# Edge features of a graph layer: segmented scans on columns, or row chains of scalar_tensor_tensor

## The chip, the cores and the metric

The kernel runs on one core of one Trainium2 chip. The metric is device time in microseconds; the time of a kernel is the median of its runs.

## What is computed

Two graph layers on 12500 nodes (256 features) and 200000 edges (96 features), the edges sorted by their target node `dst`. The first layer, the one that matters here, sums and maximizes the edge features over each node's incoming edges and feeds both to an MLP; the second is a two-layer graph attention.

```python
def _L0_gnn_ref(x, edge_attr, u, W1, b1, W2, b2, edge_index, batch):
    col = edge_index[1]                       # dst, sorted
    out1 = jax.ops.segment_sum(edge_attr, col, num_segments=n)
    cnt = jax.ops.segment_sum(jnp.ones((E, 1)), col, num_segments=n)
    out2 = jax.ops.segment_max(edge_attr, col, num_segments=n)
    out2 = jnp.where(cnt > 0, out2, 0)
    out3 = out1 / jnp.maximum(cnt, 1.0)
    h = jnp.concatenate([x, out1, out2, out3, u[batch]], axis=1)
    h = jax.nn.relu(h @ W1 + b1) @ W2 + b2
    return h + x
...
h = relu(layernorm(x));  x = x + _L0_gnn_ref(h, edge_attr_96, ...)
h = relu(layernorm(x));  x = x + _L1_gnn_ref(h, ...)     # attention, twice
```

## The kernel before

The kernel is a row of stages, each a block of programs for the engines with a barrier behind it (`stage`): `setup`, `structure` (counts edges per node and loads the edge indices), `masks`, `edge_scan`, `node_mlp`, then per attention layer `open_layer`, `attention` and `close_layer`. Nothing of one stage starts before the barrier of the one before, except what an engine's queue still has in flight.

`edge_scan` computes, for every edge, the sum and the maximum over the edges of the same target up to and including it; these two running rows of 96 go to the HBM tensor `rows` (one row of 192 numbers an edge). `node_mlp` later fetches the row of each node's last edge. The edges, padded to 200704, lie transposed: features on 96 partitions, edges along the free dimension. There are 49 groups (NG) of 4096 edges, double buffered, each in 8 chunks of 512.

- SyncE loads a group of the transposed edges (`ea`, from `ea_t`) and of the marks `keep_sum` (1 where an edge has the same target as the one before; `structure` makes them from two loads of the targets, `nat` and `nat_prev`), and stores a finished group of rows.
- TensorE spreads a chunk's marks over 96 partitions (`pK`) and, a chunk later, transposes the finished chunk back to rows (`pR`).
- ScalarE makes the maximum's start marks (`start`) and copies the transposed rows to `out_rows`.
- VectorE runs two `tensor_tensor_scan` a chunk (L1009: sum, L1011: maximum); the state goes on from one chunk to the next through the last column of `run`.

Semaphores alone set the order; the loop over groups is written out at both ends and runs in turns of two in the middle (`steps`).

Of the kernel before, what the change touches and what calls it, by code (L numbers as in the profile page):

```python
# [6 lines left out]
F32 = mybir.dt.float32  # L7
# [6 lines left out]
P = 128  # L14
# [52 lines left out]
def structure(nc, s, io, dr, keep):  # L67

    NT, NP, NI, KT, NB, ET, EP = s.NT, s.NP, s.NI, s.KT, s.NB, s.ET, s.EP
    EW = EP // P  # L70
    JB = 14
    with stage(nc, "structure") as (c, sem):
        sb = lambda n, sh, dt=F32: c.enter_context(nc.sbuf_tensor(n, sh, dt))
        nat = sb("nat", [P, EW], I32)
        nat_prev = sb("nat_prev", [P, EW], I32)
        keep_sum = sb("keep_sum", [P, EW], BF16)
# [37 lines left out]
        loaded, masks, lasts, iotas = sem("loaded"), sem("masks"), sem("lasts"), sem("iotas")  # L114
# [4 lines left out]
        t_in, t_out, stored = sem("t_in"), sem("t_out"), sem("stored")  # L119
# [77 lines left out]
        def _(v):  # L197
# [678 lines left out]
def edge_scan(nc, s, io, dr):  # L876

    GT = 32
    GE = GT * P
    CH = 512
    NC = GE // CH
    NG = s.ET // GT
    PT = 2
    with stage(nc, "edge_scan") as (c, sem):
        sb = lambda n, sh, dt=F32: c.enter_context(nc.sbuf_tensor(n, sh, dt))
        ea = sb("ea", [EF, 2, GE])
        run = sb("run", [EF, 2, 2, GE])  # L890
        out = sb("out_rows", [P, 2, GT, 2 * EF])
        keeps = sb("keeps", [1, 2, GE], BF16)
        start = sb("start", [EF, 4, CH])
        ones = sb("ones_ef", [1, EF], BF16)
        ident = c.enter_context(nc.sbuf_tensor("ident_ef", [P, P], F32))
        ident_i = c.enter_context(nc.sbuf_tensor("ident_efi", [P, P], I32))
        pK = [c.enter_context(nc.psum_tensor(f"pK{i}", [EF, CH], F32)) for i in range(4)]
        pR = [c.enter_context(nc.psum_tensor(f"pR{i}", [P, PT, 2 * EF], F32)) for i in range(4)]
        ea_in = [sem("ea_in0"), sem("ea_in1")]
        stored = [sem("rows_stored0"), sem("rows_stored1")]  # L900
        setup, masked, scanned, turned = sem("setup"), sem("masked"), sem("scanned"), sem("turned")
        start_ready, copied, summed = sem("start_ready"), sem("copied"), sem("summed")
        passed = sem("passed")
        block = c.enter_context(nc.Block())
        loop_end = 2 + max(0, (NG - 2 - 2) // 2) * 2
        RPC = CH // P // PT

        @block.sync
        def _(sp):
            def load(at):  # L910
                sp.dma_start(ea[:, at.par, :], io["ea_t"][:, bass.ds(at.n * GE, GE)]).then_inc(ea_in[at.par], 16)
                sp.dma_start(keeps[:, at.par, :], dr["keep_sum"].rearrange("(g e) -> g e", e=GE)
                             [bass.ds(at.n, 1), :]).then_inc(ea_in[at.par], 16)

            def step(at, n):
                if n is None or n + 2 < NG:
                    sp.wait_ge(scanned, at.n * NC + (NC + 2))
                    load(at.plus(2))
                sp.wait_ge(copied, at.n * (NC * RPC) + (NC * RPC + 4))
                sp.dma_start(dr["rows"].rearrange("(g k p) f -> g p k f", p=P, k=GT)[bass.ds(at.n, 1), :, :, :]  # L920
                             .rearrange("o p k f -> (o p) k f"), out[:, at.par, :, :]).then_inc(stored[at.par], 16)

            load(At(0, 0))
            load(At(0, 1))
            steps(sp, 0, 2, loop_end, NG, step)
            sp.wait_ge(stored[0], 16 * ((NG + 1) // 2))
            sp.wait_ge(stored[1], 16 * (NG // 2))

        @block.gpsimd
        def _(g):  # L930
            g.memset(ones[:, :], 1.0).then_inc(setup, 1)
            g.iota(ident_i[:, :], pattern=[[1, P]], base=0, channel_multiplier=-1).then_inc(setup, 1)
            g.wait_ge(setup, 2)

        @block.tensor
        def _(pe):
            def turn_rows(at, i):
                pe.wait_ge(scanned, at.n * NC + (i + 3))
                pe.sem_inc(passed, 1)
                for r in range(RPC):  # L940
                    pe.wait_ge(copied, at.n * (NC * RPC) + (i * RPC + r + 1))
                    pe.sem_inc(passed, 1)
                    for k in range(PT):
                        e0 = i * CH + (r * PT + k) * P
                        for m in range(2):
                            mm = pe.transpose(pR[(i * RPC + r) % 4][:, k, m * EF:(m + 1) * EF],  # L946
                                              run[:, at.par, m, e0:e0 + P], ident[0:EF, 0:EF])
                    mm.then_inc(turned, 1)

            def mask(at, i):  # L950

                if i == 0:
                    pe.wait_ge(ea_in[at.par], at.half * 32 + 32)
                pe.matmul(pK[i % 4][:, :], ones[:, :], keeps[:, at.par, i * CH:(i + 1) * CH],  # L954
                          start=True, stop=True).then_inc(masked, 1)

            def step(at, n):
                for i in range(NC):
                    pe.wait_ge(scanned, at.n * NC + i)
                    pe.sem_inc(passed, 1)  # L960
                    if i + 1 < NC:
                        mask(at, i + 1)
                    elif n is None or n + 1 < NG:
                        mask(at.plus(1), 0)
                    if n != 0 or i:
                        turn_rows(at.plus(-1) if i == 0 else at, (i - 1) % NC)

            pe.wait_ge(setup, 3)
            pe.sem_inc(turned, 2 * NC * RPC)
            mask(At(0, 0), 0)  # L970
            steps(pe, 0, 2, loop_end, NG, step)
            turn_rows(At(0, NG - 1), NC - 1)

        @block.scalar
        def _(a):
            def start_of(at, i):
                a.wait_ge(masked, at.n * NC + (i + 1))
                a.activation(start[:, i % 4, :], pK[i % 4][:, :], ACT.Copy, bias=-BIG, scale=BIG).then_inc(start_ready, 1)  # L978

            def step(at, n):  # L980
                for i in range(NC):
                    if i + 2 < NC:
                        start_of(at, i + 2)
                    elif n is None or n + 1 < NG:
                        start_of(at.plus(1), i + 2 - NC)
                    for q in range(i * RPC, (i + 1) * RPC):
                        a.wait_ge(turned, at.n * (NC * RPC) + (q + 1 + 2 * NC * RPC))
                        if q == 0 and (n is None or n >= 2):
                            a.wait_ge(stored[at.par], at.half * 16)
                        a.activation(out[:, at.par, q * PT:(q + 1) * PT, :], pR[q % 4][:, :, :],  # L990
                                     ACT.Copy).then_inc(copied, 1)

            start_of(At(0, 0), 0)
            start_of(At(0, 0), 1)
            a.sem_inc(copied, 4)
            steps(a, 0, 2, loop_end, NG, step)

        @block.vector
        def _(v):
            def step(at, n):  # L1000
                for i in range(NC):
                    cols = slice(i * CH, (i + 1) * CH)
                    v.wait_ge(start_ready, at.n * NC + (i + 1))
                    if i == 0:
                        v.wait_ge(ea_in[at.par], at.half * 32 + 32)
                    v.wait_ge(turned, at.n * (NC * RPC) + ((i + 1) * RPC))
                    v.wait_ge(scanned, at.n * NC + (i + 2))
# [5 lines left out]

            v.memset(run[:, 1, :, GE - 1:GE], 0.0).then_inc(summed, 1)
            v.wait_ge(setup, 2)
            v.tensor_scalar(ident[:, :], ident_i[:, :], 0.0, None, ALU.is_equal).then_inc(setup, 1)
            v.wait_ge(summed, 1)
            v.sem_inc(scanned, 2)
            steps(v, 0, 2, loop_end, NG, step)
# [691 lines left out]
```

## Time and profile before

| | us |
|---|---|
| median of 3 runs (8688.39 to 8706.22) | 8690.19 |
| the profiled execution | 8696.11 |
| its span in the trace | 8694.4 |
| VectorE busy in the span | 4616.7 |
| TensorE busy in the span | 5968.0 |

The trace holds one profiled execution. Its own time stands 5.9 us above the median of the runs. All places in the trace are us from the span's start.

### The profile page before, as it was taken

The numbers are of one execution on the slowest core, as the hardware profiler recorded it, in microseconds if no ns is written. First come the engines' busy times: TensorE is split into PE (matmuls) and PEld (weight loads), VectorE is DVE, ScalarE is ACT, GpSimd is POOL, SyncE is SP. The second block draws the span as 40 slices with busy tenths as digits, with TensorE's granted clock in tenths as the row PEclk, the third lists the DMA queues.
The fourth block names the chain that finished last, engine by engine and source line by source line (L and its number), as shares of the span: only waits on it lengthen the run. The fifth ranks groups of instructions, "written<-read, shape, count | busy, mean of one in ns | idle before, by whom it ended". The sixth has DMA issues, their size and how long they took to land. (4 is left out here: it accounts for less than half of the span.)

```text
span 8694.4 us, 131231 instructions
## 1 busy us (share of the span) xinstructions
PE 5968.0 (69%) x27189; PEld 4279.9 (49%) x27190; DVE 4616.7 (53%) x11852; ACT 3556.4 (41%) x9725; POOL 3699.3 (43%) x4023
## 2 busy tenths in 40 slices
PE   0488887999998566666666666666666666666661
PEld 0255556888887344444444444444444444444440
DVE  6799993333332455555555555654444444444448
ACT  3266661112121355455554555443343333343330
POOL 5000000000000565566665665445665555556556
PEclk9655558999999677777787777656777777777775
DMA  1488872111110333333333333332333333333336
GB/s 46 136 239 239 236 233 65 33 34 33 34 33 27 83 93 92 91 93 94 91 93 91 92 93 92 72 83 80 86 87 86 84 85 85 84 85 86 85 85 183
DMA packets 553877, 835.44 MB, mean 96 GB/s; under 512 B 121704, under 2 KB 426799, under 8 KB 549071
## 3 DMA queue, kind: packets, MB, share of 16 engines
q0 software_dynamic: 168832, 459.31, 19.3%
q1 hardware_dynamic: 384994, 375.55, 15.1%
q8 instruction: 21, 0.34, 0.0%
q14 instruction: 30, 0.25, 0.0%
HBM read 620.21 MB, written 212.60 MB: 96 GB/s over the span
## 5 line engine op out<-in xcount | busy, mean ns | idle before, releaser
L534 POOL DMA_INDIRECT rows<-table_d,idx x3328 | 3155.1, 948 | 2159.8 <-issue 864.4
L585 PE MATMUL pG<-rows,onehot 128*128 128x264 f32 (+1 forms) x6656 | 2488.6, 521 | 89.1 <-issue 51.6
L798 DVE TENSOR_TENSOR acc<-acc,pG 128x264 f32 (+1 forms) x3328 | 1402.6, 421 | 1117.0 <-PE pG L585 541.6
L585 PEld LDWEIGHTS pG<-rows,onehot 128*128 128x128 f32 x6656 | 1598.9, 256 | 507.4 <-issue 115.0
L693 ACT ACTIVATE rows<-rows 128x64 f32<-128x64 f32 (+1 forms) x4576 | 1320.4, 377 | 26.0 <-issue 18.8
L660 ACT ACTIVATE onehot<-pQ 128x512 f32<-128x512 f32 x832 | 459.4, 590 | 1271.3 <-PE pQ L552 753.1
L1151 POOL COPY idx_agg<-k_end 128x2 int32 (+1 forms) x49 | 9.0, 184 | 2219.5 <-DVE feat L1311 1214.1
L946 PE MATMUL pR<-ident_ef,run 96*128 96x96 f32 x3136 | 593.2, 370 | 160.9 <-DVE run L1011 160.6
L946 PEld LDWEIGHTS pR<-ident_ef,run 96*128 96x128 f32 x3136 | 489.5, 224 | 347.7 <-issue 347.7
L552 PE MATMUL pQ<-k_nrow,drow 128*128 128x128 bf16 x3328 | 364.1, 275 | 425.9 <-issue 425.9
L668 ACT ACTIVATE onehotT<-pQ 128x512 bf16<-128x512 f32 x832 | 464.9, 595 | 310.6 <-PE pQ L562 156.5
L552 PEld LDWEIGHTS pQ<-k_nrow,drow 128*128 128x128 bf16 x3328 | 297.6, 127 | 510.7 <-issue 487.1
L990 ACT ACTIVATE out_rows<-pR 128x384 f32<-128x384 f32 x784 | 385.4, 492 | 328.6 <-PE pR L946 272.2
L562 PE MATMUL pQ<-drow,k_nrow 128*128 128x512 bf16 x832 | 344.0, 465 | 253.2 <-ACT onehot L660 110.7
L1009 DVE TENSOR_TENSOR_SCAN run<-pK,run,ea 96x512 f32<-96x512 f32 x392 | 501.3, 1279 | 27.8 <-ACT start L978 10.1
L1011 DVE TENSOR_TENSOR_SCAN run<-start,run,ea 96x512 f32<-96x512 f32 x392 | 492.3, 1256 | 0.0
L1226 ACT ACTIVATE hid<-pM1a,b 128x256 f32<-128x256 f32 x196 | 93.0, 474 | 914.1 <-PE pM1a L1183 914.1
L600 PE MATMUL pS<-k_ident,z 128*64 128x128 f32 (+1 forms) x208 | 72.6, 349 | 464.6 <-DVE z L724 366.4
L781 DVE TENSOR_TENSOR rows<-rows,pA 128x1024 f32<-128x1024 f32 x312 | 377.8, 1211 | 0.0
L1215 PE MATMUL pM<-w,hid 128*128 128x256 f32 x1568 | 346.5, 379 | 0.0
L978 ACT ACTIVATE start<-pK 96x512 f32<-96x512 f32 x392 | 232.5, 594 | 264.1 <-PE pK L954 227.2
L741 DVE COPY lrow<-R 1x4 f32<-1x4 f32 (+1 forms) x208 | 33.0, 158 | 564.0 <-remote 316.1
(269 smaller groups left out, 7945.4 us busy)
## 6 DMA issues: line engine op xcount, KB each, us to landing
rows_d<-out_rows SPq DMA_DIRECT2D x49, 3072.0 KB
ea<-in_ea_t SPq DMA_DIRECT2D x49, 1536.0 KB
rows<-table_d,idx POOLq DMA_INDIRECT x3328
hrow_cl<-table_d SPq DMA_DIRECT2D x196, 128.0 KB
tab<-tab_d SPq DMA_DIRECT2D x520, 40.0 KB
table_d<-g_rows SPq DMA_DIRECT2D x49, 260.0 KB
table_d<-grow_cl SPq DMA_DIRECT2D x98, 128.5 KB
x_rows<-in_x SPq DMA_DIRECT2D x49, 256.0 KB
```

The lines of the kernel that those rows point to most:

```text
L534: g.indirect_dma_start(out=rows[:, par, k, 0:XF + H], out_offset=None, in_=table, in_offset=bass.IndirectOffsetOnAxis(ap=idx[:, par, k:k + ...
L552: mm = pe.matmul(pQ[q % 2][:, k - q * QT, :], drow[:, par, k, :], keep["nrow"][:, :], start=True, stop=True, skip_group_check=True)
L585: pe.matmul(pG[k % 4][:, 0:W], onehot[:, par, k, :], rows[:, par, k, :], start=True, stop=True).then_inc(aggregated, 1)
L660: a.activation(onehot[:, par, q * QT:(q + 1) * QT, :].rearrange("p k e -> p (k e)"), pQ[q % 2][:, :, :].rearrange("p k e -> p (k e)"), ACT ...
L668: a.activation(onehotT[:, q * QT:(q + 1) * QT, :].rearrange("p k e -> p (k e)"), pQ[q % 2][:, :, :].rearrange("p k e -> p (k e)"), ACT.Rel ...
L693: ins = a.activation(at, at, ACT.Copy, scale=rows[:, par, k, XF + h:XF + h + 1])
L781: v.tensor_tensor(part, part, by, ALU.mult).then_inc(weighed_dve, 1)
L798: v.tensor_tensor(at, at, pG[k % 4][:, 0:W], ALU.add).then_inc(added, 1)
L946: mm = pe.transpose(pR[(i * RPC + r) % 4][:, k, m * EF:(m + 1) * EF], run[:, at.par, m, e0:e0 + P], ident[0:EF, 0:EF])
L990: a.activation(out[:, at.par, q * PT:(q + 1) * PT, :], pR[q % 4][:, :, :], ACT.Copy).then_inc(copied, 1)
L1009: v.tensor_tensor_scan(run[:, at.par, 0, cols], pK[i % 4][:, :], ea[:, at.par, cols], run[:, src, 0, lastc:lastc + 1], ALU.mult, ALU.add)
L1011: v.tensor_tensor_scan(run[:, at.par, 1, cols], start[:, i % 4, :], ea[:, at.par, cols], run[:, src, 1, lastc:lastc + 1], ALU.add, ALU.max ...
```

## The change

The edge stage is written anew as `edge_chains`. The edges stay in rows (a new host layout `ea`, not transposed): each of the 128 partitions takes a run of 1568 consecutive edges, with the 96 features along the free dimension. VectorE goes through the run edge by edge with two `scalar_tensor_tensor` each: sum = before x same + edge, and maximum = max(before + cut, edge), where `same` (1 or 0) and `cut` (0 or -1e30) are per-partition scalars, one column for each step. The results are already rows, so the masks on TensorE, the scaling and copying on ScalarE and the transposes go. There are again 49 groups, of 32 steps on 128 partitions, with three buffers; SyncE loads, ScalarE's queue stores.

A run that begins in the middle of a node's edges lacks what the runs before it have summed. This is mended at the end: each partition's first node that starts inside the run (`head`) is found, the carries from run to run are made with two scans over 128 columns (between two transposes), one row of each run is fetched from `rows` by an indirect DMA, corrected and stored back by another.

`nat`, `nat_prev` and the comparison move from `structure` into the new stage; `keep_sum` in HBM is gone.

```diff
@@ structure
         def _(sp):
             sp.dma_start(last_i[:, :], io["dst"].rearrange("(t e) -> t e", e=P)[:, P - 1:P]
                          .rearrange("t e -> e t"), allow_slow_non_contiguous=True).then_inc(lasts, 16)
-            sp.dma_start(nat[:, :], io["dst"].rearrange("(p e) -> p e", p=P)).then_inc(loaded, 16)
-            sp.dma_start(nat_prev[:, :], io["dst_prev"].rearrange("(p e) -> p e", p=P)).then_inc(loaded, 16)
-            sp.wait_ge(masks, 1)
-            sp.dma_start(dr["keep_sum"].rearrange("(p e) -> p e", p=P), keep_sum[:, :]).then_inc(stored, 16)
-            sp.wait_ge(stored, 16)
...
-            v.wait_ge(loaded, 32)
             v.wait_ge(iotas, 1)
-            v.tensor_tensor(keep_sum[:, :], nat[:, :], nat_prev[:, :], ALU.is_equal).then_inc(masks, 1)
@@ edge stage
-def edge_scan(nc, s, io, dr):
+def edge_chains(nc, s, io, dr, keep):
+
+    EW = s.EP // P
+    G = next(g for g in range(32, 0, -1) if EW % g == 0)
+    NG = EW // G
+    BUFS = 3
...
+        ea = sb("ea", [P, BUFS, G, EF])
+        run = sb("run", [P, BUFS, G, 2, EF])
...
+        LAST = (NG - 1) % BUFS
+        eav = io["ea"].rearrange("(p e) f -> p e f", p=P)
+        runv = dr["rows"].rearrange("(p e) f -> p e f", p=P)
 
         @block.sync
         def _(sp):
+            sp.dma_start(nat[:, :], io["dst"].rearrange("(p e) -> p e", p=P)).then_inc(nat_in, 16)
+            sp.dma_start(nat_prev[:, :], io["dst_prev"].rearrange("(p e) -> p e", p=P)).then_inc(nat_in, 16)
+            for g in range(NG):
+                if g >= BUFS:
+                    sp.wait_ge(chained, 2 * G * (g - BUFS + 1))
+                sp.dma_start(ea[:, g % BUFS, :, :], eav[:, g * G:(g + 1) * G, :]).then_inc(ea_in[g % BUFS], 16)
+
+        @block.scalar
+        def _(a):
+            for g in range(NG):
+                a.wait_ge(chained, 2 * G * (g + 1))
+                a.dma_start(runv[:, g * G:(g + 1) * G, :],
+                            run[:, g % BUFS, :, :, :].rearrange("p e m f -> p e (m f)")).then_inc(stored[g % BUFS], 16)
+            for i in range(BUFS):
+                a.wait_ge(stored[i], 16 * len(range(i, NG, BUFS)))
 
         @block.gpsimd
         def _(g):
+            g.iota(count_i[:, :], pattern=[[1, EW]], base=0, channel_multiplier=0).then_inc(counted, 1)
+            g.iota(first_i[:, :], pattern=[[0, 1]], base=-1, channel_multiplier=EW).then_inc(counted, 1)
+            g.wait_ge(heads, 1)
+            for i in range(BUFS):
+                g.wait_ge(stored[i], 16 * len(range(i, NG, BUFS)))
+            g.indirect_dma_start(out=fix[:, :, :].rearrange("p m f -> p (m f)"), out_offset=None, in_=dr["rows"],
+                                 in_offset=bass.IndirectOffsetOnAxis(ap=head_i[:, 0:1], axis=0)).then_inc(fix_in, 16)
+            g.wait_ge(fixed, 2)
+            g.indirect_dma_start(out=dr["rows"], out_offset=bass.IndirectOffsetOnAxis(ap=head_i[:, 0:1], axis=0),
+                                 in_=fix[:, :, :].rearrange("p m f -> p (m f)"), in_offset=None).then_inc(fix_out, 16)
+            g.wait_ge(fix_out, 16)
 
         @block.tensor
         def _(pe):
...
         @block.vector
         def _(v):
+            v.memset(begin[:, 0, :], 0.0).then_inc(masked, 1)
+            v.memset(begin[:, 1, :], -BIG).then_inc(masked, 1)
+            v.wait_ge(nat_in, 32)
+            v.tensor_tensor(same[:, :], nat[:, :], nat_prev[:, :], ALU.is_equal).then_inc(masked, 1)
+            v.wait_ge(masked, 3)
+            v.tensor_scalar(cut[:, :], same[:, :], -1.0, BIG, ALU.add, ALU.mult).then_inc(masked, 1)
+            v.wait_ge(masked, 4)
+
+            for e in range(EW):
+                g, k = e // G, e % G
+                if k == 0:
+                    v.wait_ge(ea_in[g % BUFS], 16 * (g // BUFS + 1))
+                    if g >= BUFS:
+                        v.wait_ge(stored[g % BUFS], 16 * (g // BUFS))
+                for m, (by, op0, op1) in enumerate(((same, ALU.mult, ALU.add), (cut, ALU.add, ALU.max))):
+                    before = begin[:, m, :] if e == 0 else run[:, (e - 1) // G % BUFS, (e - 1) % G, m, :]
+                    if e:
+                        v.wait_ge(chained, 2 * e + m - 1)
+                    v.scalar_tensor_tensor(out=run[:, g % BUFS, k, m, :], in0=before, scalar=by[:, e:e + 1],
+                                           in1=ea[:, g % BUFS, k, :], op0=op0, op1=op1).then_inc(chained, 1)
+
...
+            v.tensor_tensor_scan(carryT[:, 0, 1:P + 1], flagT[:, 0, :], endT[:, 0, :], carryT[:, 0, 0:1],
+                                 ALU.mult, ALU.add).then_inc(carried, 1)
+            v.tensor_tensor_scan(carryT[:, 1, 1:P + 1], flagT[:, 1, :], endT[:, 1, :], carryT[:, 1, 0:1],
+                                 ALU.add, ALU.max).then_inc(carried, 1)
...
+            v.wait_ge(fix_in, 16)
+            v.scalar_tensor_tensor(out=fix[:, 0, :], in0=carry[:, 0, :], scalar=same[:, 0:1], in1=fix[:, 0, :],
+                                   op0=ALU.mult, op1=ALU.add).then_inc(fixed, 1)
+            v.scalar_tensor_tensor(out=fix[:, 1, :], in0=carry[:, 1, :], scalar=cut[:, 0:1], in1=fix[:, 1, :],
+                                   op0=ALU.add, op1=ALU.max).then_inc(fixed, 1)
+            v.wait_ge(fixed, 2)
```

How the instructions stand on VectorE where the edge stage begins. Before: the memset and the identity, and then the scans of a chunk in pairs (the order names a scan by its kind of operands, SCALAR_TENSOR_TENSOR; `run` is the running result, `pK` and `start` the marks).

```order
L998 UNCONDITIONAL_BRANCH
L1014 MEMSET run 96x2
L1016 TENSOR_SCALAR ident_ef<-ident_efi 128x128
L1009 SCALAR_TENSOR_TENSOR run<-pK,run,ea 96x512
L1011 SCALAR_TENSOR_TENSOR run<-start,run,ea 96x512
```

Now: the two masks over all steps (`same_e`, `cut_e`), and then the first steps of the chains, written out without a loop.

```order
L950 UNCONDITIONAL_BRANCH
L952 MEMSET begin_e 128x96
L953 MEMSET begin_e 128x96
L955 TENSOR_TENSOR same_e<-nat,nat_prev 128x1568
L957 TENSOR_SCALAR cut_e<-same_e 128x1568
L970 SCALAR_TENSOR_TENSOR run<-begin_e,same_e,ea 128x96
L970 SCALAR_TENSOR_TENSOR run<-begin_e,cut_e,ea 128x96
L970 SCALAR_TENSOR_TENSOR run<-run,same_e,ea 128x96
L970 SCALAR_TENSOR_TENSOR run<-run,cut_e,ea 128x96
```

The comparison of `nat` with `nat_prev` has come here from the structure stage, and the pair of L970 then stands 1568 times in a row, 96 columns on 128 partitions each, in place of 392 pairs of 512 columns on 96.

On GpSimd the edge stage made two small tiles before; the stage behind it began with the fetch of the nodes' rows (`agg_rows`).

```order
L929 UNCONDITIONAL_BRANCH
L931 MEMSET ones_ef 1x96
L932 IOTA ident_efi 128x128
L49 UNCONDITIONAL_BRANCH
L51 ISA
L1144 UNCONDITIONAL_BRANCH
L1151 COPY idx_agg<-k_end 128x2
```

Now the fetch and the store of the heads' rows (`fix_e`) stand ahead of that barrier.

```order
L922 UNCONDITIONAL_BRANCH
L924 IOTA count_i 128x1568
L925 IOTA first_i 128x1
L929 DMA fix_e<-rows_d,head_i 128x192
L932 DMA rows_d<-fix_e,head_i 200704x192
L49 UNCONDITIONAL_BRANCH
L51 ISA
L1139 UNCONDITIONAL_BRANCH
L1146 COPY idx_agg<-k_end 128x2
```

Two indirect DMAs have been added, the first behind all stores of the stage, the second behind the first and two VectorE instructions; the barrier waits for the second.

## Rows read from the trace of the kernel before

**Rows 1.** The page's first part: busy us (share of span) xinstructions of each engine.

```profile
PE 5968.0 (69%) x27189; PEld 4279.9 (49%) x27190; DVE 4616.7 (53%) x11852; ACT 3556.4 (41%) x9725; POOL 3699.3 (43%) x4023
```

**Rows 2.** Windows: edge stage, start of the MLP, MLP; busy us, clock, DMA share.

```profile
core 0: us, PE busy (x) PEld busy (x) DVE busy (x) ACT busy (x) POOL busy (x), PEclk, DMA share, GB/s
...
400.00:1300.00 900.00, 757.13 (x3248) 504.47 (x3246) 885.31 (x722) 568.40 (x1082) 0.00 (x0) 0.50 0.80 236
...
1400.00:2700.00 1300.00, 1237.26 (x5910) 1068.99 (x5909) 416.10 (x1408) 262.47 (x619) 94.38 (x135) 1.00 0.11 33
1340.00:1370.00 30.00, 13.56 (x50) 11.68 (x51) 11.41 (x34) 3.52 (x6) 2.11 (x3) 0.54 0.40 94
```

**Rows 3.** Groups by line, 322 to 1328 us: the scans; busy us, mean ns.

```profile
L1009 DVE TENSOR_TENSOR_SCAN run<-pK,run,ea 96x512 f32<-96x512 f32 x392 | 501.3, 1279 | 27.8 <-ACT start L978 10.1
L1011 DVE TENSOR_TENSOR_SCAN run<-start,run,ea 96x512 f32<-96x512 f32 x392 | 492.3, 1256 | 0.0
```

**Rows 4.** Timeline of the edge stage, start and end: start us, us, instruction.

```profile
322.27 0.32 SPq L911 DMA_DIRECT2D ea<-in_ea_t  x1
...
332.96 1.28 DVE L1009 TENSOR_TENSOR_SCAN run<-pK,run,ea 96x512 f32<-96x512 f32 x1 [10.07 <-ACT start L978]
...
1312.14 1.25 DVE L1011 TENSOR_TENSOR_SCAN run<-start,run,ea 96x512 f32<-96x512 f32 x1
...
1315.76 0.37 SPq L920 DMA_DIRECT2D rows_d<-out_rows  x1
1328.08 0.18 POOL L1151 COPY idx_agg<-k_end 128x2 int32<-128x2 int32 x1 [1005.45 <-POOLq L52]
```

**Rows 5.** Instructions of line 1580: duration ns min/median/max, first and last start.

```profile
L1580 DVE SCALAR_TENSOR_TENSOR t_cl<-acc,ga_cl,xrow_cl x98: 471/940/1023, 8525.5 to 8690.2; 128x256 f32<-128x256 f32 x98
```

**Rows 6.** Timeline of VectorE in the attention stage.

```profile
8039.77 0.34 DVE L763 SCALAR_TENSOR_TENSOR mx<-tab,pS,m 16x128 f32<-16x128 f32 x1
8040.04 0.42 DVE L798 TENSOR_TENSOR acc<-acc,pG 128x258 f32 x1
8040.38 0.27 DVE L767 TENSOR_TENSOR zm<-pS,mx 16x128 f32<-16x128 f32 x1
```

**Rows 7.** Timeline of VectorE in the MLP stage.

```profile
1358.23 0.69 DVE L1317 TENSOR_TENSOR res<-x_rows,h_rows 128x512 f32<-128x512 f32 x1 [0.34 <-ACT h_rows L1236]
1358.96 0.72 DVE L1319 TENSOR_TENSOR res<-res,b 128x512 f32<-128x512 f32 x1
```

**Rows 8.** Windows with one transfer each: first load, stores, w1h, w1e.

```profile
324.00:336.00 12.00, 1.80 (x5) 0.75 (x6) 2.91 (x3) 1.56 (x3) 0.00 (x0) 0.50 0.99 226
503.00:510.00 7.00, 5.86 (x27) 3.81 (x26) 6.89 (x6) 4.36 (x9) 0.00 (x0) 0.50 1.09 371
...
1331.00:1333.00 2.00, 0.00 (x0) 0.00 (x0) 0.00 (x0) 0.00 (x0) 1.18 (x3) 0.50 1.05 416
1333.30:1337.30 4.00, 0.00 (x0) 0.00 (x0) 0.00 (x0) 0.00 (x0) 0.99 (x2) 0.50 1.03 234
```

**Rows 9.** DMA issues: count and KB each.

```profile
rows_d<-out_rows SPq DMA_DIRECT2D x49, 3072.0 KB
ea<-in_ea_t SPq DMA_DIRECT2D x49, 1536.0 KB
```

**Rows 10.** Timeline of VectorE at the start of the structure stage.

```profile
10.29 0.96 DVE L200 CAST last_f<-last_i 1x1568 f32<-1x1568 int32 x1 [8.44 <-DMA last_i<-in_dst]
...
13.97 1.79 DVE L204 TENSOR_TENSOR keep_sum<-nat,nat_prev 128x1568 bf16<-128x1568 int32 x1 [2.71 <-DMA nat_prev<-in_dst_prev]
15.68 0.20 DVE L205 CAST node<-node_i 128x98 f32<-128x98 int32 x1
```

**Rows 11.** Timeline: the last indirect loads of two kinds, and their readers.

```profile
165.02 0.94 POOL L148 DMA_INDIRECT rows<-in_dst,full_i  x1 [0.30 <-issue]
167.93 2.03 DVE L237 TENSOR_TENSOR le<-rows,node 128x1792 f32<-128x1792 int32 x1 [15.71 <-DMA rows<-in_dst,full_i]
...
232.51 0.95 POOL L156 DMA_INDIRECT k_S<-in_src,icol_i  x1 [0.30 <-issue]
240.28 1.03 DVE L311 CAST d<-k_D 128x1664 f32<-128x1664 int32 x1 [55.62 <-PEq L52]
```

More of the change, by code:

```diff
@@ L113, in structure @@
         pp = [c.enter_context(nc.psum_tensor(f"pa{i}", [P, 512], F32)) for i in range(2)]
-        loaded, masks, lasts, iotas = sem("loaded"), sem("masks"), sem("lasts"), sem("iotas")
+        lasts, iotas = sem("lasts"), sem("iotas")
         vec, pool_, bc, bc_used = sem("vec"), sem("pool_"), sem("bc"), sem("bc_used")
@@ L118, in structure @@
         last_ready, counted_dve, counted_act = sem("last_ready"), sem("counted_dve"), sem("counted_act")
-        t_in, t_out, stored = sem("t_in"), sem("t_out"), sem("stored")
+        t_in, t_out = sem("t_in"), sem("t_out")
         block = c.enter_context(nc.Block())
@@ L873, in steps @@
         step(At(0, n, per), n)
-def edge_scan(nc, s, io, dr):
[L881 to L887, printed above, removed]
-        sb = lambda n, sh, dt=F32: c.enter_context(nc.sbuf_tensor(n, sh, dt))
[L889 to L903, printed above, removed]
@@ new lines, in edge_chains @@
+def edge_chains(nc, s, io, dr, keep):
[3 more added lines that the diff above has]
+    BUFS = 3
+    with stage(nc, "edge_chains") as (c, sem):
+        sb = lambda n, sh, dt=F32: c.enter_context(nc.sbuf_tensor(n, sh, dt))
+        ea = sb("ea", [P, BUFS, G, EF])
+        run = sb("run", [P, BUFS, G, 2, EF])
+        begin = sb("begin_e", [P, 2, EF])
+        nat = sb("nat", [P, EW], I32)
+        nat_prev = sb("nat_prev", [P, EW], I32)
+        same = sb("same_e", [P, EW])
+        cut = sb("cut_e", [P, EW])
+        count_i = sb("count_i", [P, EW], I32)
+        place = sb("place_e", [P, EW])
+        first_i = sb("first_i", [P, 1], I32)
+        head = sb("head", [P, 1])
+        head_i = sb("head_i", [P, 1], I32)
+        whole = sb("whole", [P, 2])
+        wide = sb("wide", [P, 2, EF])
+        endT = sb("end_T", [EF, 2, P])
+        flagT = sb("flag_T", [EF, 2, P])
+        carryT = sb("carry_T", [EF, 2, P + 1])
+        carry = sb("carry_e", [P, 2, EF])
+        fix = sb("fix_e", [P, 2, EF])
+        pE = c.enter_context(nc.psum_tensor("pE", [EF, 4, P], F32))
+        pC = c.enter_context(nc.psum_tensor("pC", [P, 2, EF], F32))
+        ea_in = [sem(f"ea_in{i}") for i in range(BUFS)]
+        stored = [sem(f"run_stored{i}") for i in range(BUFS)]
+        nat_in, counted, masked, chained = sem("nat_in"), sem("counted"), sem("masked"), sem("chained")
+        heads, turned, carried, back, fixed = sem("heads"), sem("turned"), sem("carried"), sem("back"), sem("fixed")
+        fix_in, fix_out = sem("fix_in"), sem("fix_out")
@@ L935, in _ @@
+            g.wait_ge(fix_out, 16)
         @block.tensor
         def _(pe):
[L937 to L996, printed above, removed]
@@ new lines, in _ @@
+            pe.wait_ge(heads, 2)
+            for m in range(2):
+                pe.matmul(pE[:, m, :], wide[:, m, :], keep["ident"][:, :], start=True, stop=True, skip_group_check=True)
+            pe.wait_ge(chained, 2 * EW)
+            for m in range(2):
+                mm = pe.transpose(pE[:, 2 + m, :], run[:, LAST, G - 1, m, :], keep["ident"][:, :])
+            mm.then_inc(turned, 1)
+            pe.wait_ge(carried, 3)
+            for m in range(2):
+                mm = pe.transpose(pC[:, m, :], carryT[:, m, 0:P], keep["ident"][0:EF, 0:EF])
@@ L998, in _ @@
+            mm.then_inc(back, 1)
         @block.vector
         def _(v):
[L1000 to L1007, printed above, removed]
-                    src, lastc = (at.par, i * CH - 1) if i else (1 - at.par, GE - 1)
-                    v.tensor_tensor_scan(run[:, at.par, 0, cols], pK[i % 4][:, :], ea[:, at.par, cols],
-                                         run[:, src, 0, lastc:lastc + 1], ALU.mult, ALU.add)
-                    v.tensor_tensor_scan(run[:, at.par, 1, cols], start[:, i % 4, :], ea[:, at.par, cols],
-                                         run[:, src, 1, lastc:lastc + 1], ALU.add, ALU.max).then_inc(scanned, 1)
@@ L1014, in _ @@
[L1014 to L1019, printed above, removed]
-            v.wait_ge(scanned, NG * NC + 2)
+            v.memset(begin[:, 0, :], 0.0).then_inc(masked, 1)
+            v.memset(begin[:, 1, :], -BIG).then_inc(masked, 1)
+            v.wait_ge(nat_in, 32)
@@ new lines, in _ @@
+            v.wait_ge(counted, 2)
+            v.scalar_tensor_tensor(out=place[:, 1:EW], in0=same[:, 1:EW], scalar=float(EW), in1=count_i[:, 1:EW],
+                                   op0=ALU.mult, op1=ALU.add).then_inc(masked, 1)
+            v.wait_ge(masked, 5)
+            v.memset(place[:, 0:1], float(EW)).then_inc(masked, 1)
+            v.wait_ge(masked, 6)
+            v.tensor_reduce(head[:, :], place[:, :], AX.X, ALU.min).then_inc(masked, 1)
+            v.wait_ge(masked, 7)
+            v.tensor_scalar(whole[:, 0:1], head[:, :], float(EW), None, ALU.is_ge).then_inc(masked, 1)
@@ new lines, in _ @@
+            v.scalar_tensor_tensor(out=head[:, :], in0=head[:, :], scalar=float(EW), in1=first_i[:, :],
+                                   op0=ALU.min, op1=ALU.add).then_inc(masked, 1)
+            v.wait_ge(masked, 9)
+            v.tensor_copy(head_i[:, :], head[:, :]).then_inc(heads, 1)
+            v.tensor_tensor(whole[:, 0:1], whole[:, 0:1], same[:, 0:1], ALU.mult).then_inc(masked, 1)
+            v.wait_ge(masked, 10)
+            v.tensor_scalar(whole[:, 1:2], whole[:, 0:1], -1.0, BIG, ALU.add, ALU.mult).then_inc(masked, 1)
@@ new lines, in _ @@
+            v.wait_ge(masked, 11)
+            for m in range(2):
+                v.tensor_copy(wide[:, m, :], whole[:, m:m + 1].to_broadcast([P, EF])).then_inc(masked, 1)
+            v.wait_ge(masked, 13)
+            v.sem_inc(heads, 1)
+            v.memset(carryT[:, 0, 0:1], 0.0).then_inc(masked, 1)
+            v.memset(carryT[:, 1, 0:1], -BIG).then_inc(masked, 1)
+            v.wait_ge(turned, 1)
+            v.tensor_copy(flagT[:, :, :], pE[:, 0:2, :]).then_inc(carried, 1)
+            v.tensor_copy(endT[:, :, :], pE[:, 2:4, :]).then_inc(masked, 1)
```

39 lines of the change are left out of this document (9 added, 30 removed).

## Prediction, made before the changed kernel was run

> **What bounds the kernel now.** I read the page first, then the windows, to find the stage. No engine is the bound of the whole run [rows 1]; it is a row of stages with barriers between them, so the change is worth what its own stage gives. From 400 to 1300 us the edge stage runs: VectorE is busy for 885.31 of 900 us, TensorE for 757.13 at a granted clock of 0.50 (1.2 GHz), the DMA engines for 0.80 of the time at 236 GB/s, GpSimd not at all [rows 2]. So VectorE sets the pace and the rest waits for it. The groups by line show with what: 392 sum scans of 1279 ns and 392 maximum scans of 1256 ns [rows 3], 993.6 us of records. The timeline gives the stage's three parts [rows 4]: 10.7 us from the first load's issue (322.27) to the first scan (332.96); 980.4 us to the end of the last scan (1312.14 + 1.25 = 1313.4); 14.7 us in which the last rows are turned and stored and the barrier passes (next stage at 1328.08). Transposes, masks and copies on TensorE and ScalarE lie beside the scans; removing them is worth nothing by itself.
>
> **The structure stage.** The two loads of nat, the comparison and its store go. There VectorE ends its cast of last_f at 10.29 + 0.96 = 11.25, waits for nat_prev until 13.97, compares for 1.79, and only then goes on, at 15.68 [rows 10]. Its next casts can now start at about 11.3: 4.3 us sooner. GpSimd's row of indirect loads, which fills the rest of that stage, hangs on the counts that follow and moves up with them. **-4.3 us**; if something else there ends last, 0.
>
> **The chain.** In place of 784 scans come 2 x 1568 = 3136 scalar_tensor_tensor of 128 x 96, each with a per-partition scalar from SBUF. No such shape is in the trace; the nearest row is L1580, the same operation with the same kind of scalar on 128 x 256, which takes 471 ns at its shortest [rows 5] (its median of 940 has GpSimd working beside it, and GpSimd is idle in the edge stage). A column costs (2.03 - 0.69) / (1792 - 512) = 1.05 ns by two plain tensor_tensor rows [rows 7, 11]. So 96 columns take 471 - 160 x 1.05 = about 304 ns.
>
> What counts is not the duration but the distance between starts. L763, a scalar_tensor_tensor of 0.34 us, started at 8039.77 and its neighbour L798 at 8040.04, 0.07 us before it was over; that one lasts 0.42 us and L767 came at 8040.38, 0.08 before its end [rows 6]. L767 waits for the result of L763, two instructions back, and lost nothing. That is the pattern here: the sum and the maximum alternate, and each waits for the instruction two before it. The wait itself costs little: L1319 waits for L1317 and starts 0.04 us after its end [rows 7]. Two distances must cover 304 + 40 = 344 ns, so the wait allows 172 ns or more; the engine's own 304 - 75 = **229 ns** is longer and holds. 3136 x 0.229 = 718 us. The first instruction of each of 49 groups has one or two waits more; I put 0.1 us on each, 5 us. **723 us in place of 980.4: -257.4.** Ends: below, about 191 ns, where the transfers take over (next part); above, 304 + 40 = 344 ns, if each had to wait for its neighbour in full. I take 229, since all neighbours in [rows 6] overlap, the waiting one too.
>
> The chain is 3136 instructions in a straight line where there was a loop, and these must be fetched; no row shows such a stretch. I take 0, because the page's other straight stretches show no wait for it, and hold a few tens of us possible.
>
> The Trainium skill speaks against this chain. "VectorE: DVE Perf Modes", section "The DRAIN you can't avoid", says that the next operation does not start until the pipe has emptied, and that chaining does not avoid it; it advises fewer, larger operations. By it the distance would be the whole duration, which is rival D below (8671 us). The trace does not agree, by the 0.07 and 0.08 us of overlap in [rows 6].
>
> **The transfers.** Per group a load of 1.57 MB and a store of 3.15 MB, as before: 49 x 1536 KB = 77.1 MB in, 49 x 3072 KB = 154.1 MB out [rows 9]. The chain wants a group every 14.8 us, 320 GB/s. Alone, the stores ran at 371 GB/s, the loads of the transposed edges only at 226, with the DMA engines full both times [rows 8]. If the loads stay that slow, 341 + 415 = 756 us are needed and the transfers pass the chain. But these loads write 96 partitions. In the next stage w1h, to 128 partitions, ran at 416 GB/s, and right after it w1e, to 96, at 234, though both have pieces of 4 KB [rows 8]. So I put the slow rate down to the 96 partitions; the new loads fill 128. At 416 and 371 the transfers need 185 + 415 = 600 us, 83% of the chain's time, and with three buffers each load and store has two groups of room. They are hidden; the cover is gone below 191 ns an instruction.
>
> [...]
>
> **Start of the stage.** Now nat and nat_prev (1.6 MB) come ahead of the first edges (1.6 MB): 3.2 MB at 416 GB/s is 7.7 us, and about 2.4 from issue to landing beside the data (the first 1.57 MB of before took 9.4 us, 7.0 of it at 226 GB/s [rows 4, 8]). The two mask operations on 128 x 1568 (some 2.9 us) fit between. About 10 us against 10.7: 0.
>
> **End of the stage.** Before: 14.7 us. Now the last store is issued with the last instruction: 3.15 MB at 371 GB/s and 2.4, 10.9 us; VectorE's search for the heads and the scans of the carries on TensorE and VectorE, some 25 small instructions, lie beside it. Behind it, in a row: an indirect load of 128 rows (0.95 to issue, 1.97 until its reader starts [rows 11]), two small VectorE instructions (0.6), an indirect store (0.95), and from there to the next stage 6.8 us, as after the last k_S load (232.51 + 0.95 to 240.28 [rows 11]). 10.9 + 11.3 = 22.2: **+7.5 us** (+3 if the indirect store ends like a plain one, +11 if it is slow).
>
> **The next stage's clock.** TensorE now comes to the MLP from idleness, not from transposes. In 1340 to 1370 us it worked 13.56 us at a mean clock of 0.54, then at 1.00 (2.4 GHz) [rows 2]. If it starts at the upper level, up to 7 us are saved; if at the lower, nothing changes, as the MLP's own work raised it here. I take 0.
>
> **Sum.** -4.3 - 257.4 + 7.5 = -254 us. The profiled execution took 8696.1 us (span 8694.4), 5.9 above the median of 8690.2; the difference is taken from both: 8442 profiled, **8436 us** as a median. About 0.2% (17 us) is what a measurement of this kernel can tell from no change.
>
> **The rivals.**
> - A, as above: VectorE sets the pace at 224 to 234 ns: 8420 to 8455 us. Chance 0.62.
> - B, the transfers set it, a little: the loads stay at 226 GB/s (756 us, from 5.5 us after the barrier, ending 764 us after it against 745 for the chain's store: +19), or the mixture runs at before's 236 / 0.80 = 295 GB/s (784 us, +47): 8455 to 8483 us, with some spill to 8520. For it: loads and stores now run side by side from two queues. Against it: the 128 partitions. 0.13.
> - C, the scalar costs less than L1580 says, and the transfers at their best rates bound it: 601 us, ending at 609: 8300 us, or anywhere up to 8420. 0.08.
> - D, no overlap: each starts when its neighbour has ended, 304 ns, 953 + 5 us: 8436 + 235 = 8671, a hair faster than now. For it: such a close alternation of waits is in no row. Against it: L767. 0.07.
> - E, slower: the 24 KB pieces of the stores run like the 16 KB pieces of the loads, so that all 231 MB move at 226 GB/s: 1023 us, ending at 1031, +286: 8722 us. It decides below 233 GB/s, where the transfers take 991 us. For it: the stores that ran at 371 GB/s had pieces of 768 B; the only pieces above 4 KB in bulk were the slow ones. Against it: w1e was slow with 4 KB pieces. 0.06.
> - F, fetching the straight code or something at the end costs a few tens of us: 8455 to 8500. 0.04.
>
> **Numbers.** The forecast is A's. The range 8300 to 8520 takes in A, B, C and F (0.87, less a little of B and F that lies above); D and E lie outside. A's own range is 8420 to 8455. Faster by over 0.2%: A, B, C, F and half of D, 0.90. Within 0.2%: the other half of D and some of E, 0.05. Slower: 0.05.
>
> **What would show it.** In the profile after: the new instructions at about 304 ns each and 14.7 us from one group's start to the next (A); gaps before a group's first instruction that end with an edge load or a store (B, E); distances equal to the duration (D). DMA share in the stage near 0.83 at about 315 GB/s. The first instruction of the chain about 4 us earlier on the clock than the first scan now, its last near 1052 us, the next stage near 1074. Counting in the structure stage from 16 us on in place of 20. The prediction is wrong if the pointer scalar, the wait two back, or the store's long pieces cost other than their nearest rows say.

## The result, and the profile after

The changed kernel takes 8443.47 us (median of 8 runs, 8428.42 to 8461.59), the kernel before 8699.35 (8 runs, 8688.39 to 8723.21): ratio 0.9704, 95% interval 0.9689 to 0.9718. The profiled execution took 8431.43 us, its span is 8429.7; that is 264.7 less than the span of before, where 254 were forecast; the medians differ by 255.9.

The first part of the page, as in [rows 1]: TensorE has 846 us less to do and VectorE 244.

```profile
PE 5122.0 (61%) x23669; PEld 3709.2 (44%) x23670; DVE 4373.0 (52%) x14224; ACT 2933.5 (35%) x8549; POOL 3696.7 (44%) x4025
```

Windows of the changed kernel: the chain; the MLP stage from 12 to 42 us after its start, which answers to the 1340 to 1370 of [rows 2], and the 30 us behind that; the first loads.

```profile
core 0: us, PE busy (x) PEld busy (x) DVE busy (x) ACT busy (x) POOL busy (x), PEclk, DMA share, GB/s
400.00:1000.00 600.00, 0.00 (x0) 0.00 (x0) 599.73 (x2618) 0.00 (x0) 0.00 (x0) 0.50 0.80 322
1076.65:1106.65 30.00, 14.86 (x53) 12.74 (x54) 11.39 (x34) 3.52 (x6) 2.11 (x3) 0.55 0.34 87
1106.65:1136.65 30.00, 30.00 (x145) 26.43 (x145) 8.66 (x30) 6.97 (x17) 2.29 (x4) 1.00 0.08 25
327.00:332.00 5.00, 0.00 (x0) 0.00 (x0) 4.03 (x17) 0.00 (x0) 0.00 (x0) 0.50 1.02 433
```

In the first row VectorE is busy without a break, all others but the DMA engines are idle, and those are at 0.80: 2618 instructions in 600 us are 229 ns each. The groups by line (from 310 to 1080 us), which answer to the scans of [rows 3]:

```profile
L970 DVE SCALAR_TENSOR_TENSOR run<-run,cut_e,ea 128x96 f32<-128x96 f32 x1567 | 480.8, 307 | 0.0
L970 DVE SCALAR_TENSOR_TENSOR run<-run,same_e,ea 128x96 f32<-128x96 f32 x1567 | 480.7, 307 | 0.3 <-DVE run L970 0.3
```

They add up to 961.5 us of records in 719 us of time, since each starts before its neighbour is over, and before them VectorE idled 0.3 us in all. The timeline of the structure stage, and of the edge stage's start and end, to be held against [rows 4] and [rows 10]:

```profile
10.06 0.96 DVE L191 CAST last_f<-last_i 1x1568 f32<-1x1568 int32 x1 [8.20 <-DMA last_i<-in_dst]
11.17 0.21 DVE L194 CAST node<-node_i 128x98 f32<-128x98 int32 x1
...
318.27 0.37 SPq L906 DMA_DIRECT2D nat<-in_dst  x1
...
328.46 0.32 DVE L970 SCALAR_TENSOR_TENSOR run<-begin_e,same_e,ea 128x96 f32<-128x96 f32 x1 [0.97 <-DMA ea<-in_ea]
328.70 0.31 DVE L970 SCALAR_TENSOR_TENSOR run<-begin_e,cut_e,ea 128x96 f32<-128x96 f32 x1
328.93 0.31 DVE L970 SCALAR_TENSOR_TENSOR run<-run,same_e,ea 128x96 f32<-128x96 f32 x1
329.15 0.31 DVE L970 SCALAR_TENSOR_TENSOR run<-run,cut_e,ea 128x96 f32<-128x96 f32 x1
...
1047.43 0.31 DVE L970 SCALAR_TENSOR_TENSOR run<-run,cut_e,ea 128x96 f32<-128x96 f32 x1
...
1047.77 0.33 ACTq L917 DMA_DIRECT2D rows_d<-run  x1
...
1057.22 0.95 POOL L929 DMA_INDIRECT fix_e<-rows_d,head_i  x1 [737.41 <-DMA rows_d<-run]
1059.90 0.32 DVE L1009 SCALAR_TENSOR_TENSOR fix_e<-carry_e,same_e,fix_e 128x96 f32<-128x96 f32 x1 [3.04 <-DMA fix_e<-rows_d,head_i]
1060.14 0.31 DVE L1011 SCALAR_TENSOR_TENSOR fix_e<-carry_e,cut_e,fix_e 128x96 f32<-128x96 f32 x1
1060.73 1.00 POOL L932 DMA_INDIRECT rows_d<-fix_e,head_i  x1 [2.55 <-DVE fix_e L1011]
1064.65 0.18 POOL L1146 COPY idx_agg<-k_end 128x2 int32<-128x2 int32 x1 [2.92 <-POOLq L52]
```

Against before, the span divides so: structure and masks -4.0 us (the edge stage begins at 318.27, not 322.27), the edge stage's start -0.5 (10.2, not 10.7), the chain -261.1 (328.46 to 1047.74 is 719.3, not 980.4), the end +2.2 (to 1064.65: 16.9, not 14.7), all the rest -1.3.

### The profile page after: what moved, and what is told of

The parts are those of the page before. It is cut to its first block and busy times, and to the rows that moved or that the text cites. A ratio compares the mean times of both kernels' runs of the same rounds, so it can differ in the third digit from the quotient of the medians.

```text
span 8429.7 us, 120116 instructions
## 1 busy us (share of the span) xinstructions
PE 5122.0 (61%) x23669; PEld 3709.2 (44%) x23670; DVE 4373.0 (52%) x14224; ACT 2933.5 (35%) x8549; POOL 3696.7 (44%) x4025
## 5 line engine op out<-in xcount | busy, mean ns | idle before, releaser
L970 DVE SCALAR_TENSOR_TENSOR run<-run,same_e,ea 128x96 f32<-128x96 f32 x1567 | 480.7, 307 | 0.3 <-DVE run L970 0.3
L970 DVE SCALAR_TENSOR_TENSOR run<-run,cut_e,ea 128x96 f32<-128x96 f32 x1567 | 480.8, 307 | 0.0
```

The costliest lines, as they stand in the source:

```text
L970: v.scalar_tensor_tensor(out=run[:, g % BUFS, k, m, :], in0=before, scalar=by[:, e:e + 1], in1=ea[:, g % BUFS, k, :], op0=op0, op1=op1).th ...
```

## The experiments

The theory: VectorE's distance of 229 ns between starts sets the stage, it comes from a price for each instruction beside the price of its columns, and the transfers lie below it at full rate. Each run below stands beside runs of the kernel before on its own chip (8707.66 us for e1 to e4, 8714.67 for e5 to e8).

### The wait and the neighbour (e1_wait_next)

```diff
-                        v.wait_ge(chained, 2 * e + m - 1)
+                        v.wait_ge(chained, 2 * e + m)
```

> The changed kernel with one edit: every step of a chain waits for the instruction directly in front of it, not for the one two in front. Theory (two neighbours overlap, and the wait two back leaves room for it): the distance between starts rises from 229 ns to the duration and the 0.03 to 0.04 us after it, 307 + 35 = 342 ns, so 3136 x 0.113 = +354 us: a chain of 1073 us, 8785 to 8800 us in all, slower than the kernel with the scans. Rival (the overlap in the trace is only how ends are recorded, and results are there at the next start): 229 ns and no change.

Measured: 8828.35 us, ratio 1.0133 (1.0112 to 1.0154): slower than before. The timeline of VectorE in the middle of its chain:

```profile
499.92 0.32 DVE L970 SCALAR_TENSOR_TENSOR run<-run,same_e,ea 128x96 f32<-128x96 f32 x1
500.27 0.32 DVE L970 SCALAR_TENSOR_TENSOR run<-run,cut_e,ea 128x96 f32<-128x96 f32 x1
500.62 0.32 DVE L970 SCALAR_TENSOR_TENSOR run<-run,same_e,ea 128x96 f32<-128x96 f32 x1
```

The distance is now 354 ns: the record of 319 (307 in the changed kernel) and 35 behind it; the chain takes 1115 us. So the gain hangs on the wait two back. The wait on the neighbour costs 125 ns, 12 ns more than forecast, since the record itself grew.

The first instruction of a group, which has two waits more, shows here. The third line is one:

```profile
488.49 0.32 DVE L970 SCALAR_TENSOR_TENSOR run<-run,same_e,ea 128x96 f32<-128x96 f32 x1
488.84 0.32 DVE L970 SCALAR_TENSOR_TENSOR run<-run,cut_e,ea 128x96 f32<-128x96 f32 x1
489.29 0.32 DVE L970 SCALAR_TENSOR_TENSOR run<-run,same_e,ea 128x96 f32<-128x96 f32 x1
```

It starts 452 ns after its neighbour, not 354; over the 48 groups behind the first this adds 5.0 us.

### Price of an instruction, price of a column (e5_halves)

Each sum and maximum in two halves, each waiting on the four back:

```diff
+                    for h in range(2):
+                        cols = slice(h * EF // 2, (h + 1) * EF // 2)
...
-                        v.wait_ge(chained, 2 * e + m - 1)
+                            v.wait_ge(chained, 4 * e + 2 * m + h - 3)
```

> Every step's sum and maximum is made in two halves of 48 columns: 6272 instructions of 128 x 48 where there were 3136 of 128 x 96, the same columns in all. Nothing is left out. Theory (a chain instruction has a price of its own that its columns don't set: by 1.05 ns a column, 48 columns fewer take 50 ns off the distance of 229): 179 ns from start to start, 6272 x 0.179 = 1123 us of chain, 404 more than the 719 of the changed kernel, about 8850 us, slower than the kernel before. Rival (the distance follows the columns alone): 115 ns, no change, about 8443 us.

Measured: 8840.17 us, ratio 1.0142 (1.0079 to 1.0205). Instructions on `run`: duration ns min/median/max, first and last start us.

```profile
L972 DVE SCALAR_TENSOR_TENSOR run<-run,same_e,ea x3134: 255/255/259, 330.0 to 1452.5; 128x48 f32<-128x48 f32 x196
L972 DVE SCALAR_TENSOR_TENSOR run<-run,cut_e,ea x3134: 255/255/259, 330.3 to 1452.8; 128x48 f32<-128x48 f32 x196
```

1122.8 us for 6268 instructions are 179 ns, as the theory had it. 229 at 96 columns and 179 at 48, taken as two points of a straight line, make 1.04 ns a column and 129 ns that no column pays for: 56% of an instruction of this chain.

### The fetched scalar, and the floor below (e2_plain_scalar)

The scalar is a constant in place of a column of `same` or `cut`; this leaves out the borders between nodes.

```diff
-                    v.scalar_tensor_tensor(out=run[:, g % BUFS, k, m, :], in0=before, scalar=by[:, e:e + 1],
+                    v.scalar_tensor_tensor(out=run[:, g % BUFS, k, m, :], in0=before, scalar=1.0 - m,
```

> The changed kernel with the per-partition scalars replaced by constants (1 and 0), which leaves out the borders between nodes: sums and maxima run on over a whole run of edges. Theory (the scalar fetched from SBUF costs some 60 ns of each instruction, as 410 ns for a 128 x 256 with a constant and 471 with a fetched scalar in the kernel before suggest at their shortest): 245 ns long and 165 to 170 ns apart, a chain of 518 to 533 us by VectorE; the transfers, 231 MB at the 430 GB/s that they show when they run, want 538 us and now set the pace, with gaps at the starts of groups that end with a load or a store. Chain 540 to 570 us, the whole 150 to 180 us shorter than the changed kernel, 8265 to 8295 us. Rival (the scalar costs nothing; two operations in one pass are dear by themselves): 229 ns and no change. Second rival (the transfers can do less when they never pause): the duration falls, but the chain stays above 600 us.

Measured: 8309.91 us, ratio 0.9535 (0.9511 to 0.9559). The instructions on `run`, and what VectorE waited for ahead of them (us, times); then the window.

```profile
L970 DVE SCALAR_TENSOR_TENSOR run<-run,ea x3134: 248/252/260, 329.2 to 909.2; 128x96 f32<-128x96 f32 x196
...
  DMA rows_d<-run: 47.0, 38
```

```profile
400.00:900.00 500.00, 0.00 (x0) 0.00 (x0) 453.02 (x2665) 0.00 (x0) 0.00 (x0) 0.50 0.96 393
```

An instruction lasts 252 ns and starts 169 after its neighbour: the fetched scalar is 60 of the 229. Now the chain could end after 3136 x 0.169 = 530 us and takes 580.6; 47.0 of the difference are waits for a store, at DMA share 0.96. That is rival C's state, with a chain 11 us above the top of what I expected. From the 12th group to the 49th a group takes 12.13 us, which is 389 GB/s. Of the 188 us that the scalars cost, 139 come through when they go; the transfers keep the rest.

### A second store (e4_store_twice)

```diff
+                a.dma_start(twin[:, g * G:(g + 1) * G, :],
+                            run[:, g % BUFS, :, :, :].rearrange("p e m f -> p e (m f)")).then_inc(stored[g % BUFS], 16)
```

> The changed kernel with every group of rows stored twice, the second time to a tensor that nobody reads: 231 MB become 385 MB. Theory (the transfers are covered at 0.80 of what the engines can do, 430 GB/s): 385 / 0.430 = 896 us, above the chain's 719; the chain stretches to about 900 us with waits for stores at the starts of groups, the instructions stay 307 ns long and 229 ns apart inside a group, and the whole is 175 to 195 us longer than the changed kernel. Rival (HBM or the queue of ScalarE gives less than 430 GB/s in steady traffic, as in the 322 GB/s seen): 385 / 0.322 = 1196 us, +480 us. Second rival (they have more room than I think): no change.

Measured: 8644.61 us, ratio 0.9922 (0.9901 to 0.9943), a chain of 897 us.

```profile
400.00:900.00 500.00, 0.00 (x0) 0.00 (x0) 392.58 (x1703) 0.00 (x0) 0.00 (x0) 0.50 1.00 428
```

With the engines full, loads and stores together move at 428 GB/s, and VectorE waits at the start of nearly every group (174.2 us in 43 waits for the second store). The distance inside a group stayed at 229. At that rate the changed kernel's 231.2 MB would need 231.2 / 0.428 = 540 us, 75% of its chain; at the pace of e2, which has the same loads and stores as the changed kernel, 49 x 12.13 = 594 us, 83%. Both are estimates.

### Were 96 partitions the reason? (e3_load_96_32, e7_one_queue_96, e8_one_queue_128)

The first cuts each load in two, the first part as wide as before's loads:

```diff
-                sp.dma_start(ea[:, g % BUFS, :, :], eav[:, g * G:(g + 1) * G, :]).then_inc(ea_in[g % BUFS], 16)
+                for lo, hi in ((0, EF), (EF, P)):
+                    sp.dma_start(ea[lo:hi, g % BUFS, :, :], eav[lo:hi, g * G:(g + 1) * G, :]).then_inc(ea_in[g % BUFS], 16)
```

> The changed kernel with each group's load cut into two, partitions 0 to 95 and 96 to 127; pieces, addresses and bytes are the same. Theory (96 partitions made the loads of the kernel before slow): the first load, before any store runs, falls from about 430 GB/s to 225 to 250 in its part of 96 partitions; a group's load takes some 7 us in place of 3.7, which with 7.3 us of store still fits in 14.7, so the whole time stays within 0.3%, but for 2 to 4 us at the start. Rival (the long pieces, or the pitch of the transposed rows, made them slow): both parts run near 430 GB/s.

Measured: 8453.13 us, ratio 0.9703 (0.9683 to 0.9722): the time of the changed kernel. Windows: the first loads, which run alone, and the middle of the stage.

```profile
327.00:332.00 5.00, 0.00 (x0) 0.00 (x0) 2.77 (x2) 0.00 (x0) 0.00 (x0) 1.00 1.06 229
400.00:900.00 500.00, 0.00 (x0) 0.00 (x0) 499.73 (x2181) 0.00 (x0) 0.00 (x0) 1.00 0.82 322
```

229 against 433 GB/s over the same five microseconds: alone, the cut loads are slow, and the chain starts 14.3 us after the stage's first issue, 4.1 later than in the changed kernel. But in the middle the share rose only from 0.80 to 0.82, and by the trace's DMA records the load's pieces of 12 KB took 460 ns in the median, as whole loads do (561 in the mean, 533 in the changed kernel); ahead of the chain they took 853. In the middle the load runs beside a store from the other queue. The two runs on one queue tell whether that is the reason: the stores go behind SyncE's loads, with the load split (96) and whole (128).

```diff
+                    sp.dma_start(runv[:, (g - BUFS) * G:(g - BUFS + 1) * G, :],
+                                 run[:, g % BUFS, :, :, :].rearrange("p e m f -> p e (m f)")).then_inc(stored[g % BUFS], 16)
```

> Loads are split into partitions 0 to 95 and 96 to 127 as in the earlier run, and the stores go through SyncE's queue too, each ahead of the load that takes its buffer, so that load and store no longer run side by side. Theory (a 96-partition load is slow where it runs alone, and was quick beside the stores because the store's pieces filled the gaps that it left): pieces of 12 KB at about 860 ns in the middle of the stage, as at its start, where the split loads ran at 230 GB/s; 335 us for the loads and 154.1 MB at 0.43 = 358 for the stores, 693 us, just hidden behind 719: 8440 to 8460 us. Rival (slow only at the start, by its three loads in a row or by the two loads of the targets ahead): 460 ns in the middle.

> Loads whole on 128 partitions, stores through SyncE's queue ahead of the load that takes their buffer: the control of the other one. Theory (partitions make the difference): pieces of 12 KB at 460 ns, DMA share near 0.75 to 0.80, the chain at 229 ns and the time as the changed kernel's, about 8443 us. Rival (sharing one queue makes loads slow): near 860 ns here too.

Measured: 8455.20 us (ratio 0.9700, 0.9668 to 0.9732) and 8467.71 (0.9715, 0.9679 to 0.9750). Pieces of 12 KB from 400 to 1000 us: 819 ns in the median with 96, 460 with 128. The middle of the stage, with 96 and with 128:

```profile
400.00:900.00 500.00, 0.00 (x0) 0.00 (x0) 499.73 (x2181) 0.00 (x0) 0.00 (x0) 0.50 0.97 322
```

```profile
400.00:900.00 500.00, 0.00 (x0) 0.00 (x0) 499.73 (x2181) 0.00 (x0) 0.00 (x0) 0.50 0.81 322
```

So a load cut at 96 partitions is slow where no store from another queue runs beside it, and there alone. That fits the loads of before, 96 wide in one piece, which shared one queue with the stores and moved at 226 GB/s. No run cuts a load at another partition, so the cut itself and the width are not told apart by these runs alone. At share 0.97 VectorE still never waits: its 2181 instructions in 500 us are the changed kernel's pace. What in the store speeds the load up stays open.

The Trainium skill, "SBUF — State Buffer", section "Door 1: The DMA port swizzle", says that DMA bandwidth depends on how many of the 16 SBUF ports the partitions reach, and its table puts partitions 0 to 95 on all 16. By that count alone the part of 96 should be as quick as a whole load. Beside a store its pieces are (460 ns); ahead of the chain (853 against 460 ns) and on one queue (819 against 460) they are not, and there the measurement decides.

### The way out of the stage (e6_many_gathers)

```diff
-            g.indirect_dma_start(out=fix[:, :, :].rearrange("p m f -> p (m f)"), out_offset=None, in_=dr["rows"],
+            for i in range(39):
+                to = spare[:, i, :, :] if i < 38 else fix[:, :, :]
+                g.indirect_dma_start(out=to.rearrange("p m f -> p (m f)"), out_offset=None, in_=dr["rows"],
```

> Ahead of the mend's fetch of the heads' rows stand 38 more fetches of the same rows into spare tiles, which nobody reads. The mend begins about 38 x 1.25 = 48 us later, so the time should be near 8490 us. What is looked at is the stretch from the end of the mend's indirect store's issue to the next stage's first GpSimd instruction: 2.9 us in the changed kernel (two indirect DMAs in that stage), 6.8 us behind the last k_S fetch of the structure stage (137 of them). Theory (GpSimd's exit from a stage grows with the number of indirect DMAs that it has issued there): 4 to 7 us. Rival (the 6.8 us belong to what those fetches brought, not to their number): 2.9 us as now.

Measured: 8510.57 us, ratio 0.9764 (0.9716 to 0.9812); 8497.13 in the profiled execution. The timeline at the stage's end:

```profile
1105.68 0.95 POOL L932 DMA_INDIRECT fix_e<-rows_d,head_i  x1 [0.30 <-issue]
...
1109.27 1.00 POOL L935 DMA_INDIRECT rows_d<-fix_e,head_i  x1 [2.63 <-DVE fix_e L1014]
1115.93 0.18 POOL L1149 COPY idx_agg<-k_end 128x2 int32<-128x2 int32 x1 [5.66 <-POOLq L52]
```

From the end of the indirect store's issue (1110.27) to the next stage 5.7 us pass, with 40 indirect DMAs in the stage, and 2.9 with 2. The store was no slower: by the DMA records its last packet ended 1.0 us behind that point in both runs (1062.73 and 1111.28). So the exit grows with the number of indirect DMAs issued before it. The 6.8 us with 137 [rows 11] fit in, but stand in another stage: that the number alone makes them is not shown. Only these three counts were seen.

## Why the prediction was right, and where it missed

- **The distance.** Forecast 304 ns of record and 229 of distance; measured 307 and 229. L1580 minus its columns [rows 5, 7, 11] gave the one, the overlap of L763 and L798 [rows 6] the other. That 229 came out to the nanosecond is luck: record and overlap were each 3 ns short. e1 and e5 show that this was the mechanism: the overlap goes when the wait is on the neighbour, and it is the same for 48 columns (255 - 179 = 76 ns) as for 96 (78). Rival D is refuted.
- **The chain's sum.** 723 forecast, 719.3 measured. The 5 us for the first instructions of groups were not spent: 47 of the 48 behind the first group start 229 or 230 ns after their neighbour. The other one, the chain's 321st instruction, starts after 581 ns; that is the chain's only gap, and its cause stays open. The price itself, 0.1 us each, was near: e1 has 98 ns and 5.0 us in all. Waiting two back leaves room that hides it. The straight code of rival F cost at most that one gap, 0.4 us.
- **The transfers.** Right that they are hidden, and 0.80 at 322 GB/s is near the 0.83 at 315. The rates that I took, 416 and 371 GB/s, are below the 428 of e4, by which the need is 540 us; but where transfers did hold VectorE up with the kernel's own loads and stores (e2), the pace makes it 594, and 600 was near. The reason for setting rivals B and E aside was half of the reason: loads of 96 partitions were slow, but e3 and e7 stay hidden with such loads, on two queues and on one. The row of w1e [rows 8] was also a weak witness: fetches of agg_rows ran beside it in that window. E's premise, long pieces at 226 GB/s, fell with the stores: a piece of 24 KB takes 912 ns in the median, the same rate as 460 for 12 KB.
- **The end.** This term was mis-sized: +7.5 forecast, +2.2 measured (16.9 us in place of 22.2). 3.9 of the 5.3 are the exit, 2.9 and not 6.8: the row that I took stands behind 137 indirect DMAs, and e6 shows that more of them make an exit longer. 1.4 are the last store, 9.5 from issue to the fetch and not 10.9. The fetch's issue and its landing took 2.7 us where 2.9 were forecast.
- **The structure stage.** -4.3 forecast, -4.0 measured at its end. That near is luck: the experiments have the same structure stage, and in the nine traces with it the edge stage begins between 318.27 and 321.60 us, 4.0 to 0.7 sooner than in the one trace of before. The counting moved less than forecast, from 20.63 to 17.70 and not to 16: the copies ahead of it wait for TensorE. It starts at 17.7 to 18.0 in all nine; the scatter arises behind it.
- **The start, and the MLP's clock.** 0 forecast for both. The start gave 0.5. The MLP stage begins at the same clock as before, 0.55 against 0.54 from 12 to 42 us after its start (a mean between the two levels of 1.2 and 2.4 GHz, and 1.00 behind it in both), and takes 1368.5 us to its last index copy (2433.19), 1369.2 before.
- **The Trainium skill's pipe rule.** Its first statement, in "VectorE: DVE Perf Modes", section "The DRAIN you can't avoid", made rival D. The same section goes on that an operation which is not held starts earlier, and "Two Vector instructions with no wait between them" says which ones are held: those whose operands start in another quadrant of 32 partitions than the last ones did. Here all tiles start at partition 0, and no instruction of the chain waits for its neighbour; the 229 ns agree with the rule read to its end, which the prediction did not do. No run here shows operands in another quadrant.
- **The total.** 8436 forecast and 8443.47 measured are nearer than the terms deserve. In the profiled pair the terms missed by 10.7 us together (264.7 for 254), chiefly at the end (5.3) and in the chain (3.7). The medians hide this, since runs of one kernel lie up to 35 us apart. Most of that arises outside the edge stage: from the MLP's last index copy to the end of the span, the nine traces took 5981 to 6023 us over the same program, while the chain of 719.3 us came out alike, within 0.03 us, in the five traces that leave its instructions as they are.

## What to carry to other kernels

Two chains that alternate, each waiting two instructions back, ran here on VectorE at a distance well under an instruction's duration (229 of 307 ns); so cost such a chain by the distance between neighbours in a timeline, and avoid a wait on the instruction just before (125 ns each here). Such slack also hides small extra waits, as at the starts of groups. Before a transfer's rate is carried over, look at what ran beside it, not at its shape alone. A row that prices the exit of a stage is a fair guide only if about as many indirect DMAs were issued before it.

## What the runs showed of the hardware that was not expected

- A per-partition scalar from SBUF costs 60 ns an instruction (e2: 229 against 169 from start to start, 307 against 252 of record).
- One core's loads and stores together went at 428 GB/s through 500 us (e4).
- TensorE's clock at the MLP's start made no difference that can be told here. In e6_many_gathers its granted clock was 1.00 (2.4 GHz) in the edge stage, where TensorE idled from 400 to 900 us, and still 1.00 as the MLP began:

```profile
400.00:900.00 500.00, 0.00 (x0) 0.00 (x0) 499.73 (x2181) 0.00 (x0) 0.00 (x0) 1.00 0.80 321
1127.93:1157.93 30.00, 14.19 (x57) 12.40 (x58) 11.38 (x34) 3.53 (x6) 2.11 (x3) 1.00 0.38 89
```

The second row stands 12 to 42 us behind that stage's start (1115.93). The stage took 1367.8 us to its last index copy (2483.77), 0.7 less than in the changed kernel, which began it at 0.55; in e3_load_96_32, which was at 1.00 there too, it took 1368.9, 0.4 more. The "up to 7 us" of the prediction are not there.
